# Two layer norms in a row from one set of statistics, and dummy matmuls on TensorE at the start

**Trace summary.** One profiled execution on the slowest core, in us unless ns is written; L12 is line 12 of the kernel. 1 busy time (PEld: TensorE's weight loads), 2 busy tenths in 40 slices (PEclk: granted clock), 3 DMA queues, 4 the chain that ended last, 5 costly groups with the idle time before them and its releaser, 6 DMA issues.

```text
span 501.0 us, 8433 instructions
## 1 busy us (share of the span) xinstructions
PE 425.4 (85%) x3262; PEld 336.9 (67%) x3262; DVE 353.3 (71%) x863; ACT 211.2 (42%) x428; POOL 102.8 (21%) x104
## 2 busy tenths in 40 slices
PE   0999899999999994416599867999998796899996
PEld 0887788888888883202334535777776564699995
DVE  5486999976776624789741349788887487886764
ACT  3464614423431101223201148887875044157761
POOL 4127078570000000000010323344330100000000
PEclk9999999999999998556759999999999998999999
DMA  8980200000000205992162743854405400009810
GB/s 270 353 233 1 84 1 2 0 1 0 2 0 1 85 0 177 379 377 74 24 229 84 267 154 135 302 182 140 168 1 181 159 1 0 1 2 316 298 60 24
DMA packets 37178, 59.75 MB, mean 119 GB/s; under 512 B 1016, under 2 KB 31240, under 8 KB 36112
## 3 DMA queue, kind: packets, MB, share of 16 engines
q1 hardware_dynamic: 37136, 59.18, 35.0%
HBM read 58.92 MB, written 0.26 MB: 118 GB/s over the span
## 4 chain that ended last, share of the span: by engine, by line
PE 69%; DVE 16%; issue 7%; ACT 5%; POOL 1%; DMA 1%; POOLq 0%; DVEq 0%; ACTq 0%
PE bank L1709 11%; PE scores L1672 9%; PE scores L2222 6%; PE scores L2037 5%; PE bank L2067 3%; PE scores L2049 3%; PE scores L1691 2%; PE bank L2049 2%; PE scores L2240 2%; PE bank L2240 2%; PE scores L1604 2%; PE scores L1961 1%; PE bank L1725 1%; PE scores L1921 1%; PE bank L1711 1%
## 5 line engine op out<-in xcount | busy, mean ns | idle before, releaser
L583 POOL TENSOR_TENSOR sb_kd<-sb_xnt,sb_kd 64x1024 fp32r<-64x1024 f32 x16 | 38.0, 2381 | 70.5 <-ACT sb_kd L755 69.6
L783 ACT ACTIVATE sb_prob<-sb_prob,sb_nmax 128x1024 f32<-128x1024 f32 x32 | 36.8, 1151 | 18.5 <-DVE sb_nmax L1352 18.3
L673 ACT ACTIVATE sb_prob<-scores,sb_nmax 128x1024 f32<-128x1024 f32 x16 | 17.8, 1114 | 56.5 <-DVE sb_nmax L1000 56.4
L1350 DVE CUSTOM_DVE_ANT_0 sb_prob<-scores,sb_maskb 128x1024 f32<-128x1024 f32 x32 | 38.8, 1214 | 1.9 <-PE scores L2037 1.9
L1672 PE MATMUL scores<-sb_cols_hi,sb_qs 128*128 128x512 f32 x128 | 39.0, 406 | 1.1 <-ACT sb_prob L675 1.1
L522 POOL TENSOR_TENSOR sb_rstd<-sb_var,sb_half 128x2 f32<-128x2 f32 x8 | 5.6, 704 | 147.4 <-DVE sb_var L894 147.3
L994 DVE TENSOR_REDUCE sb_mx<-scores 128x1 f32<-128x1024 f32 x16 | 19.6, 1224 | 15.7 <-PE scores L1677 15.7
L1709 PE MATMUL bank<-sb_pt,sb_ctx 128*128 128x256 f32 x128 | 29.0, 379 | 0.0
L1567 PE MATMUL scores<-sb_identb 128*128 128x512 bf16 x70 | 17.3, 405 | 12.7 <-DVE sb_pt L1247 12.7
L1672 PEld LDWEIGHTS scores<-sb_cols_hi,sb_qs 128*128 128x128 f32 x128 | 23.0, 189 | 6.5 <-ACT sb_prob L675 1.3
L2037 PE MATMUL scores<-sb_kd,sb_qd_hi 128*128 128x512 f32 x64 | 24.2, 460 | 3.3 <-DVE sb_qd_lo L1335 2.9
(11 more groups left out here) (496 smaller groups left out, 1179.2 us busy)
## 6 DMA issues: line engine op xcount, KB each, us to landing
sb_xnt<-in_ctxt SPq DMA_DIRECT2D x8, 1024.0 KB, 4.9
sb_ctx<-in_ctx SPq DMA_DIRECT2D x6, 1024.0 KB, 7.0
sb_ring<-in_w1b SPq DMA_DIRECT2D x4, 1024.0 KB, 6.0
sb_ring<-in_w2b SPq DMA_DIRECT2D x4, 1024.0 KB, 8.5
sb_wA<-in_w1b SPq DMA_DIRECT2D x4, 1024.0 KB, 5.2
sb_wA<-in_w2b SPq DMA_DIRECT2D x4, 1024.0 KB, 8.3
sb_ring<-in_w2a SPq DMA_DIRECT2D x3, 1024.0 KB, 7.7
sb_ring<-in_w1a SPq DMA_DIRECT2D x2, 1024.0 KB, 7.5
```

What stands on the lines that cost most here:

```text
L583: pool.tensor_tensor(kd[N:P, n % HALVES, :], kraw[N:P, n // 2 % 2, n % 2, :], kd[N:P, n % HALVES, :].bitcast(F32), ALU.subtract).then_inc( ...
L783: act.activation(smd[:, k % 2, :], smd[:, k % 2, :], ACT.Exp, bias=nmax[:, k:k + 1], scale=1.0 / 16.0, accum_out=sums[:, k, 0:1]).then_inc ...
L1350: link(v.tensor_tensor_reduce(smd[:, k % 2, :], pair, maskb[:, :], 1.0, MASKED * 100.0, ALU.add, ALU.max, mx[:, k:k + 1]))
```

**Starting point.**

| what | value |
|---|---|
| time, median of 3 runs | 507.19 us (503.37 to 507.6) |
| profiled execution, own time | 502.81 us |
| its span | 501.0 us |
| TensorE busy | 425.4 us (85%) |
| VectorE busy | 353.3 us (71%) |
| ScalarE busy | 211.2 us (42%) |
| GpSimd busy | 102.8 us (21%) |

**Task.**

```python
def _layernorm(x, axis=-1, eps=1e-05):
    m = jnp.mean(x, axis=axis, keepdims=True)
    v = jnp.var(x, axis=axis, keepdims=True)
    return (x - m) / jnp.sqrt(v + eps)

# first cross attention, called with latents = _layernorm(x)
ln = _layernorm(latents, gamma_lat, beta_lat)
q = ln @ Wq + bq

# first feed-forward, called with x = _layernorm(x)
xn = (flat - mu) * jax.lax.rsqrt(var + 1e-05) * ln_scale + ln_bias
x_attn = xn @ attn_w.T + attn_b + flat

# the block
x = x + _L0_xattn_ref(ctx_1024, _layernorm(x, axis=-1), ...)
x = x + _L0_attn_ref(_layernorm(x, axis=-1), ...)
x = x + _L0_ffn_ref(_layernorm(x, axis=-1), ...)
x = x + _L1_xattn_ref(_layernorm(x, axis=-1), ctx_1024, ctx_1024, mask, ...)
x = x + _L1_attn_ref(_layernorm(x, axis=-1), ...)
x = x + _L1_ffn_ref(_layernorm(x, axis=-1), ...)
```

**Modification.** A helper `double_norm` takes mean and variance of x once and writes two variances side by side: v + eps, and v (1 + eps) + eps². One GpSimd operation raises all four columns to the power -0.5, and `normed` writes xa straight from x with the second pair and, at the feed-forward, xl with the first pair after it. At the start xl is no longer written. The number of roots on GpSimd falls from eight to six, so their numbers shift. The semaphore `consts` is now raised twice: once when `ones` is filled, where TensorE begins 17 dummy matmuls (128x128 weights, 512 columns, bf16) into a bank not yet in use, and once when all constants are done. TensorE's matmuls with xl wait for a semaphore of their own.

```diff
+WARM = 17
...
-            pool.memset(ones[:, :], 1.0)
+            pool.memset(ones[:, :], 1.0).then_inc(sem["consts"], 1)
...
-            def norm_root(n):
+            def norm_root(n, columns=T):
 
                 pool.wait_ge(sem["var_ready"], n + 1)
-                pool.tensor_tensor(rstd[:, 0:T], var[:, 0:T], half[:, 0:T], ALU.pow).then_inc(sem["rstd_ready"], 1)
+                pool.tensor_tensor(rstd[:, 0:columns], var[:, 0:columns], half[:, 0:columns], ALU.pow).then_inc(sem["rstd_ready"], 1)
...
-            pool.wait_ge(sem["consts"], 1)
-            norm_root(0)
-            norm_root(1)
+            pool.wait_ge(sem["consts"], 2)
+            norm_root(0, 2 * T)
             ctx_root(0).then_inc(sem["ctx_rstd"], 1)
...
-            for n in range(2, 5):
-                norm_root(n)
+            norm_root(1)
+            norm_root(2, 2 * T)
...
+            def double_norm(src, meanwhile=None):
+
+                v.bn_stats(stats[:, 0, :], src[:, 0, :])
+                link(v.bn_stats(stats[:, 1, :], src[:, 1, :]))
+                v.bn_aggr(mv[:, 0, :], stats[:, 0, :])
+                link(v.bn_aggr(mv[:, 1, :], stats[:, 1, :]))
+                v.tensor_scalar(var[:, 0:T], mv[:, 0:T, 1], EPS, None, ALU.add)
+                v.tensor_scalar(var[:, T:2 * T], mv[:, 0:T, 1], 1.0 + EPS, EPS * EPS, ALU.mult, ALU.add).then_inc(sem["var_ready"], 1)
+                norms[0] += 1
+                if meanwhile:
+                    meanwhile()
+                v.wait_ge(sem["rstd_ready"], norms[0])
+
+            def normed(dst, src, lo):
+
+                for t in range(T):
+                    ins = v.tensor_scalar(dst[:, t, :], src[:, t, :], mv[:, t, 0:1], rstd[:, lo + t:lo + t + 1], ALU.subtract, ALU.mult)
+                return ins
...
-            layer_norm(x, xl, None, softplus_inputs)
-            layer_norm(xl, xa, "lat")
+            double_norm(x, softplus_inputs)
+            normed(xa, x, T).then_inc(sem["double_norm"], 1)
...
-            layer_norm(x, xl, None)
-            layer_norm(xl, xa, "norm_out")
+            double_norm(x)
+            normed(xa, x, T).then_inc(sem["norm_out"], 1)
+            normed(xl, x, 0).then_inc(sem["double_norm"], 1)
...
             pe.wait_ge(sem["consts"], 1)
-            pe.wait_ge(sem["lat"], 1)
+            filler = ones[:, :].bitcast(BF16)
+            for _ in range(WARM):
+                mm(bk(7), filler[:, 0:P], filler[:, 0:P].unsqueeze(1).broadcast_to([P, 4, P]), start=True, stop=True)
+            pe.wait_ge(sem["consts"], 2)
+            pe.wait_ge(sem["double_norm"], 1)
...
+                if o == 0:
+                    pe.wait_ge(sem["double_norm"], 2)
                 for t in range(T):
 
                     ins = mm(dst[:, t * P:(t + 1) * P], xl[:, t, o * P:(o + 1) * P], ident[:, :], start=False, stop=t == T - 1)
```

More of the change, by code:

```diff
@@ L80 @@
 EVENTS = LOADS + (
-    "vector_step", "pool_step", "scalar_step", "consts", "var_ready", "rstd_ready", "ctx_var", "ctx_rstd", "lat",
+    "vector_step", "pool_step", "scalar_step", "consts", "var_ready", "rstd_ready", "ctx_var", "ctx_rstd", "double_norm",
     "lat_psum", "lat_done", "q_psum", "q_done", "f_psum", "ctx_normed", "prep_psum",
@@ L570, in _ @@
             pool.memset(arena_q[:, 3072:4096], 0.0).then_inc(sem["zeroed"], 1)
-            for n in range(2, 5):
-                norm_root(n)
-            pool.wait_ge(sem["rstd_ready"], 5)
+            norm_root(1)
+            norm_root(2, 2 * T)
+            pool.wait_ge(sem["rstd_ready"], 3)
             for n in range(TILES_D // 2):
@@ L578, in _ @@
                     pool.wait_ge(sem["kd_lo"], 2)
-                    norm_root(5)
-                    pool.wait_ge(sem["rstd_ready"], 6)
+                    norm_root(3)
+                    pool.wait_ge(sem["rstd_ready"], 4)
                     pool.wait_ge(sem["norm_out"], 3)
@@ L585, in _ @@
             pool.wait_ge(sem["kd_lo"], TILES_D // 2)
-            norm_root(6)
+            norm_root(4)
             pool.memset(arena_u[:, 0:1024], 0.0).then_inc(sem["zeroed"], 1)
-            norm_root(7)
+            norm_root(5)
         @block.scalar
@@ L595, in _ @@
             act.wait_ge(sem["cols"], 16)
-            act.wait_ge(sem["consts"], 1)
+            act.wait_ge(sem["consts"], 2)
             act.wait_ge(sem["aux_in"], 1)
```

**Effect.** Run time stayed within half a per cent, down by 0.41%.

| | before | after |
|---|---|---|
| time, median (20 runs each) | 505.77 us (502.92 to 507.96) | 503.61 us (500.49 to 507.11) |
| ratio after / before | | 0.9959, 95% interval 0.9941 to 0.9978 |
| span of the profiled execution | 501.0 us | 498.6 us |
| mean granted TensorE clock, profiled execution | 0.937 | 0.934 |

The change makes the kernel 0.41% faster, 2.1 us, where 4.8 us were forecast. The profiled execution of the changed kernel is the fastest of its 20, and that of the kernel before took 502.81 us, less than any of its 20: both traces show lucky cases.

What follows compares the result with a forecast made beforehand. At the start one chain through x, norm, transposes and query projection sets the end, with weights then holding the projection: 1.6 us from the earlier start plus 3.2 us from the filler, 507.2 less 4.8 gives 502.4 us, range 498.5 to 506.0.

Steps and rivals of the forecast that it cites:

- The start: Query projection: xa comes 2.8 us sooner less about 0.2, but weights land near 10.9 us, so only 1.6 us is won.
- The pace: Query projection: early dummies let eight heads take 6.9 us instead of 10.12 us, 3.2 us more won.
- contrary case: Wait for projection weights: TensorE, idle some 2.5 us, falls to slow pace; only 1.6 us remain, 505.6 us.
- time won here should last: After the first 25 us: weight folding and 150 us of nearly always busy TensorE should keep the 4.8 us won.
- The second double norm: At the second double norm: xa done at 257.0 us, TensorE in bias matmuls and eight fillers until 261.1 us; wins nothing.
- The base: Whole kernel: 507.2 us as the time before, from which the 4.8 us gain was subtracted.

**Why the prediction promised twice the gain.**

The main cause of the outcome: in the trace of the change, an earlier start of the query projection and its faster pace had won 3.9 us by the first tile of the scores (the matmuls of the queries with the context), and 1.55 us of that was lost at the second, where TensorE's granted clock had fallen back to 0.50. In another trace the clock had fallen already in the wait for the projection's weights. Both places follow the early dummies and give TensorE little to do. With more work put there the same change won more: 0.9918 of the time before with wider bias matmuls and two dummies ahead of the second scores, 0.9897 with 12 dummies in the wait for the weights, instead of 0.9959.

- **The start.** The prediction had the projection held by its weights, which would land near 10.9 us, and 1.6 us won. The mechanism was right: its idle time ends with that transfer. The size was off: the weights took 9.15 us, not 8.6, and landed at 11.42 us, so 0.93 us were won in the trace. With the dummies taken out and the merged norms kept, the projection started at 11.32 us and the kernel took 0.9983 of the time before, about 0.9 us less, which its interval (0.9955 to 1.0011) does not tell from nothing.
- **The pace.** The prediction took 3.2 us from eight heads at 0.86 us each. In the change's trace the dummies sped up near 6.4 us and ended at 7.64 us, just ahead of the transposes of xa, and the projection took 7.14 us instead of 10.12, 2.98 us won. But that trace is of the fastest of 20 executions, and the forecast took the fast pace as kept across the 3.18 us for which TensorE waits for the weights. With the dummies alone added to the kernel before, the clock fell near 9.8 us, the projection took 9.21 us, and the time was 0.9992 of that before. In a trace of the change with more work ahead of the second scores, which alters nothing up to the projection, the projection took 8.71 us. Without any early dummies it took 8.87 to 10.12 us in three traces, so these two had little or nothing from them. The prediction named this fall as its contrary case; how often it strikes the change is not shown.
- **The step that failed outright: "time won here should last".** The prediction gave as its reason that TensorE is then busy for 150 us. At the second tile's scores 1.55 of 3.90 us were gone: these took 4.61 us instead of 3.06, with the granted clock at 0.50 from about 33.6 to 37 us, after a stretch of 64 one-column bias matmuls and eight small transposes (the profile counts TensorE busy there for 3.39 of 3.80 us). The same slow scores stood in all three traces that had early dummies and that stretch as it was (4.61, 4.61, 4.57 us), in neither of the two without early dummies (3.06, 3.07), and in none with more work put there (3.06, 3.08, 3.05). That extra work took the change from 503.61 to 502.12 us, about the 1.55 us lost.
- **The second double norm.** Forecast: no gain, since the bias matmuls and eight dummies ahead of the transposes set the end. So it was: 14.73 us before, 14.93 us after, from the attention's output projection to the feed-forward's attention matmuls.
- **The base, and luck.** The forecast of 502.4 us came within 1.2 us of the measured 503.6, but its gain of 4.8 us was 2.7 us too high. Its base, 507.2 us, was the median of three runs; over 20 it is 505.8 us. The base that was 1.4 us too high hid half of the gain that did not come.

The mean granted clock of whole executions points the same way (median 0.931 in 20 of the change, 0.929 in 12 with the dummies alone, 0.934 in 25 of the kernel before), but it takes in every later fall of the clock too and does not show where the time went.

In the trace of the change the 17 dummies went from 0.43 us each to 0.21 us near 6.4 us. The Trainium skill (TensorE: Matmul & The Clock Gate, "What's actually happening") says that the slow state is the default and activity releases it; here the trace agrees. The Trainium skill (TensorE: Matmul & The Clock Gate, "HAM oscillation — how this bites in real kernels") tells of waits, there for DMA, that send the engine back to the slow clock after each burst. With only the dummies added to the kernel before, the trace shows the same in a wait for the norm and its eviction: 0.50 from 9.8 to 16.7 us. The first of these sections of the Trainium skill also says that the moment of the change depends on the phase at the kernel's start. The projections without early dummies, 10.12, 10.02 and 8.87 us in three traces, fit that, though no run here shows the phase.

What stays open: why the second scores were slow in every trace with early dummies and that stretch as it was, though the same stretch stood in the kernel before. Three and two traces do not exclude chance. More work in that stretch of the kernel before gave 0.9989 (0.9961 to 1.0017), so little or nothing is to be had there without the change. Nor is it shown why the 12 dummies in the wait for the weights won 4.9 us by the medians, more than the lead at the start in their trace (4.1 us, and 2.5 us after the second scores), while the kernel with both places filled took 0.9926 (0.9902 to 0.995). The three filled kernels are not told apart by 6 to 8 runs each.

**What to carry to other kernels.**

Dummy matmuls at the start are worth only what the clock keeps until the work arrives: follow TensorE from the last dummy to the first long matmul, and fill the wait (here 12 dummies in the 3 us for the weights took the change from 0.9959 to 0.9897 of the time before, in 6 runs). Look then for the next stretch with little work, in which the won time can go again. A shorter chain on VectorE wins only up to the next thing its consumer waits for, here a weight load at one place and TensorE's own bias matmuls and dummies at the other.

A trace is one execution. Here the traces of the kernel before and of the change were both of the fastest, and other traces differed from them by up to 4.5 us behind the start, where nothing had been edited, so a gain of 2 us had to be read from 20 runs and from the stretch that was edited.

**What the runs showed of the hardware that was not expected.**

The granted clock reads 1.00 in the first microseconds of each trace, while the matmuls run at half pace (dummies of 0.43 us in the trace of the change, a projection of over 10 us in that of the kernel before); once the matmuls have sped up, the granted clock and the durations agree. The pace of the durations is the one to trust at the start.

Much later, from 427 us on, 20 dummies ahead of the expert counts ran at quite different paces from trace to trace: about 4.5 us in three of the eight, among them the kernel before and the change, and 6.1 to 7.0 us in the five others. The timeline of the kernel before:

```profile
426.95 4.48 PE L1567 MATMUL scores<-sb_identb 128*128 128x512 bf16 x20
```

and of the kernel before with the thin stretch filled:

```profile
427.28 6.98 PE L1567 MATMUL scores<-sb_identb 128*128 128x512 bf16 x20
```

With nothing changed there, this alone moves the matmuls behind them by over 2 us. It is likely part of why single executions of the kernel before lie up to 5 us apart; that is not shown, as only one of them was traced.
